# A decoder block on one core: row sums of the attention weights by one product per chunk, context loaded during the MLP, first roots from statistics

**Profiler page.** The page is one execution under the profiler, slowest core; times in us unless marked ns, Lnnn a source line. Parts: engine busy times, 40 slices in busy tenths (PEclk is TensorE's granted clock), DMA queues, the critical chain, the costliest instruction groups (busy, mean ns, idle before and its releaser), DMA issues. The chain is left out here.

```text
span 1357.6 us, 19294 instructions
## 1 busy us (share of the span) xinstructions
PE 1210.2 (89%) x6430; PEld 1005.4 (74%) x6430; DVE 913.8 (67%) x2006; ACT 638.1 (47%) x1084; POOL 259.9 (19%) x324
## 2 busy tenths in 40 slices
PE   7968997699999999999999999999647999999950
PEld 5437894478777777877777787777547999999950
DVE  4645545788855668875557987466765777777747
ACT  4334534354443335443344444343315777777743
POOL 3016001200000000000000000000024666666623
PEclk8868997799999999999999999999657999999985
DMA  5000005000000000000000000060741111111143
GB/s 199 1 0 11 22 17 183 0 1 1 1 0 0 1 0 1 1 1 0 1 1 0 1 1 1 1 247 1 247 157 32 44 43 46 43 43 43 42 145 126
DMA packets 33378, 57.86 MB, mean 43 GB/s; under 512 B 3550, under 2 KB 24480, under 8 KB 32928
## 3 DMA queue, kind: packets, MB, share of 16 engines
q1 hardware_dynamic: 27664, 42.59, 8.9%
q0 software_dynamic: 4416, 12.06, 2.9%
q10 hardware_dynamic: 1232, 2.36, 0.5%
HBM read 44.68 MB, written 12.32 MB: 42 GB/s over the span
## 5 line engine op out<-in xcount | busy, mean ns | idle before, releaser
L714 POOL TENSOR_TENSOR x_E_rest<-x_E_rest 128x512 f32<-128x512 f32 x12 | 15.6, 1298 | 669.5 <-ACT x_E_rest L708 669.5
L75 PE MATMUL x_psum<-x_sn_lo,x_kq_hi 128*128 128x512 f32 (+1 forms) x312 | 126.5, 405 | 10.8 <-PEq L1170 9.3
L75 PE MATMUL x_psum<-x_p_lo,x_v_hi 128*128 128x512 f32 (+1 forms) x312 | 128.3, 411 | 5.2 <-DVE x_p_lo L905 5.2
L76 PE MATMUL x_psum<-x_sn_hi,x_kq_lo 128*128 128x512 f32 (+1 forms) x312 | 123.5, 396 | 0.0
L76 PE MATMUL x_psum<-x_p_hi,x_v_lo 128*128 128x512 f32 (+1 forms) x312 | 123.5, 396 | 0.0
L77 PE MATMUL x_psum<-x_p_hi,x_v_hi 128*128 128x512 f32 (+1 forms) x312 | 123.4, 396 | 0.0
L77 PE MATMUL x_psum<-x_sn_hi,x_kq_hi 128*128 128x512 f32 (+1 forms) x312 | 122.9, 394 | 0.0
L75 PE MATMUL e_bank<-e_w_lo,e_g_hi 128*128 128x256 f32 x368 | 107.5, 292 | 0.1
L75 PE MATMUL e_bank<-e_xT_lo,e_w_hi 128*128 128x256 f32 x368 | 105.4, 286 | 1.5 <-DVE e_xT_lo L1777 1.4
L837 ACT ACTIVATE x_e<-x_e,x_inv 128x1024 f32<-128x1024 f32 (+1 forms) x39 | 45.0, 1153 | 129.7 <-DVE x_inv L922 129.6
L76 PE MATMUL e_bank<-e_xT_hi,e_w_lo 128*128 128x256 f32 x368 | 105.1, 286 | 0.0
(11 more groups left out here) (381 smaller groups left out, 3259.2 us busy)
## 6 DMA issues: line engine op xcount, KB each, us to landing
w<-in_w SPq DMA_DIRECT2D x16, 1024.0 KB, 12.5
w<-scratch_results SPq DMA_DIRECT2D x8, 512.0 KB, 7.8
sT<-in_xT ACTq DMA_DIRECT2D x4, 512.0 KB, 12.2
a_x<-in_x SPq DMA_DIRECT2D x4, 512.0 KB, 7.9
scratch_x<-a_h SPq DMA_DIRECT2D x4, 512.0 KB, 2.6
r_x<-scratch_x SPq DMA_DIRECT2D x4, 512.0 KB, 5.5
scratch_x<-r_x SPq DMA_DIRECT2D x1, 2048.0 KB, 12.1
w<-scratch_x SPq DMA_DIRECT2D x1, 2048.0 KB, 8.1
```

Source lines behind the costliest of these rows:

```text
L75: pe.matmul(out, w_hi, x_lo, start=start, stop=False)
L76: pe.matmul(out, w_lo, x_hi, start=False, stop=False)
L714: pool.tensor_tensor(sq[:, 0], sq[:, 0], sq[:, 1], ALU.add).then_inc(sum_ok, 1)
```

**Timings so far.**

| what | us |
|---|---|
| median of 3 runs (lowest, highest) | 1352.5 (1349.87, 1355.73) |
| the profiled execution, its span | 1359.38, 1357.6 |
| TensorE busy, VectorE busy, ScalarE busy, GpSimd busy | 1210.2, 913.8, 638.1, 259.9 |
| last product of the MLP starts; preparation's first work; first scores | 204.10; 212.47; 257.69 |
| TensorE without work ahead of the first scores | 9.30 |
| row sums, first pass (32 products of one column) | 385.41 to 397.4 |
| `x_rw` with epsilon, its reciprocal | 0.17, 0.25 |
| four diagonals (`x_E_first<-ident,x_rw`), each chunk | 0.87 |
| scaling of one chunk's updates (`x_e<-x_e,x_psum`) | 1.22 |
| first gate product of the first pass | 418.09 |

**Computes.**

```python
def rmsnorm(x, w): return x * rsqrt(mean(x * x, -1) + 1e-6) * w
Pn = rmsnorm(P, input_norm_w)              # P: the context, 1601 rows
k_proj, v_proj = Pn @ Wk.T, Pn @ Wv.T
for _ in range(3):
    q = rmsnorm(slots, slot_norm_w) @ Wq.T
    attn = softmax(q @ k_proj.T / 16, axis=-2)            # over the slots
    attn = attn / (sum(attn, axis=-1) + 1e-6)             # over the context
    slots = gru_cell(attn @ v_proj, slots, wi, wh, bi, bh)
```

**Patch.** Per pass, the 32 products that sum `acc` over partitions into columns, their inverse, its diagonals and the four broadcasts are gone. Instead one product per chunk, `ones` by `acc` (128x512), gives the sums on all partitions in banks 4 to 7, and VectorE inverts each bank into SBUF (`row_inv`). The epsilon goes into the first term of `acc`. The context's transpose and Wk, Wq, Wv are loaded behind the MLP's weights, into the top of SBUF. The reciprocal roots of the slots' squares for the first pass come from the layer norm's variances, in 14 steps at the end of the MLP block, and all four chunks are spread and split in the preparation, none in the first pass.

```diff
             sp.dma_start(rows[:], io["mlp_b2"].partition_broadcast(P)).then_inc(ld_b, 16)
+            early = shared["early"]
+            for name in ("wk", "wq", "wv", "cxT"):
+                sp.dma_start(early[name][:], io["y_" + name]).then_inc(shared["ld_early"], 16)
+            sp.dma_start(early["cols"][:], io["x_cols"]).then_inc(shared["ld_early"], 16)
             sp.wait_ge(consts, 1)
...
                 last.then_inc(x1_ok, 1)
+
+            k.step(v.tensor_tensor(ss[:], rs[:], rs[:], ALU.mult))
+            k.step(v.tensor_tensor(ss[:], ss[:], mv[:, :, 1], ALU.mult))
+            k.step(v.tensor_scalar(ss[:], ss[:], EPS_RMS, None, ALU.add))
+            rsqrt_steps(v, k, shared["slot_rs"][:], ss[:], tmp[:, 0:NT])
 
...
                 tiles = slice(c * TPC, (c + 1) * TPC)
-                v.wait_ge(stat_mm, g + 1)
+                v.wait_ge(stat_mm, g - NC + 1)
                 k.step(v.tensor_scalar(st[:, 0, tiles], bank[4 + c % 2][:, 0:TPC], 1.0 / D, EPS_RMS, ALU.mult, ALU.add))
                 rsqrt_steps(v, k, st[:, 1, tiles], st[:, 0, tiles], st[:, 2, tiles])
-                if self.reused(c):
+                self.spread(v, st[:, 1], g, c)
+
+            def spread(self, v, values, g, c):
+                if g >= 2:
                     v.wait_ge(bc_mm, g - 1)
-                factors(v, self.diag, st[:, 1], c % 2, diag_ok, range(c * TPC, (c + 1) * TPC))
...
-        row_diag = [E_first[:, 0, chunk(i)] for i in range(2)]
+        row_inv = [E_first[:, i // 2, chunk(i % 2)] for i in range(NC)]
...
-                act.wait_ge(s_ok, it * GH + 1)
-                norm.squares(act, it * NC + LAST, LAST)
-                slots_hi(act, LAST)
-                norm.keep(act, it * NC + LAST, LAST)
+                if it > 0:
+                    act.wait_ge(s_ok, it * GH)
+                    norm.squares(act, it * NC + LAST, LAST)
+                    slots_hi(act, LAST)
+                    norm.keep(act, it * NC + LAST, LAST)
...
-                            v.tensor_scalar(total, src, inv[0:n, m, 2:3], None, ALU.mult).then_inc(acc_ok, 1)
+                            v.tensor_scalar(total, src, inv[0:n, m, 2:3], EPS_RMS / P, ALU.mult, ALU.add).then_inc(acc_ok, 1)
                         else:
...
-                slots_lo(v, it * NC + LAST, LAST)
+                if it > 0:
+                    slots_lo(v, it * NC + LAST, LAST)
                 scale(0, 2)
                 scale(1, 0)
-                norm.rms(v, k, it * NC + LAST, LAST)
+                if it > 0:
+                    norm.rms(v, k, it * NC + LAST, LAST)
                 scale(1, 1)
...
                     v.wait_ge(U_ok, it * NC + c + 1)
-                    v.wait_ge(rbc_mm, it * NC + c + 1)
-                    v.tensor_tensor(U[c], U[c], bc(bank[4 + c], 1, DH), ALU.mult).then_inc(u_ok, 1)
+                    v.wait_ge(row_inv_ok, it * NC + c + 1)
+                    v.tensor_tensor(U[c], U[c], bc(row_inv[c], 1, DH), ALU.mult).then_inc(u_ok, 1)
 
                 for m in range(1, MT):
                     weights_lo(MT + m)
                     if m == 1:
                         add_weights(MT - 1)
-                    if m == 8:
-
-                        v.wait_ge(row_mm, it + 1)
-                        k.step(v.tensor_scalar(rw[:], bank[4][:, 0:NT], EPS_RMS, None, ALU.add))
-                        k.step(v.reciprocal(rw[:], rw[:]))
                     if 8 <= m < 8 + NC:
-                        c = m - 8
-                        if c >= 2:
-                            v.wait_ge(rbc_mm, it * NC + c - 1)
-                        factors(v, row_diag, rw, c % 2, rdiag_ok, range(c * TPC, (c + 1) * TPC))
+                        v.wait_ge(row_mm, it * NC + m - 7)
+                        v.reciprocal(row_inv[m - 8], bank[m - 4]).then_inc(row_inv_ok, 1)
...
                 for i, (m, c) in enumerate(multiplied):
                     score(m, c)
-                    if (m, c) == (1, 1):
+                    if (m, c) == (1, 1) and it > 0:
                         norm.square_sums(pe, it * NC + LAST, LAST)
-                    if (m, c) == (0, 3):
+                    if (m, c) == (0, 3) and it > 0:
                         norm.broadcast(pe, it * NC + LAST, LAST)
                     if c == LAST and m >= 2:
...
 
-                def row_broadcast(c):
-                    pe.wait_ge(rdiag_ok, it * NC + c + 1)
-                    pe.matmul(bank[4 + c], ones[:], row_diag[c % 2], start=True, stop=True).then_inc(rbc_mm, 1)
...
                         pe.wait_ge(U_ok, it * NC + 2)
                     if 3 <= m < 3 + NC:
-                        for t in range((m - 3) * TPC, (m - 2) * TPC):
-                            last = pe.matmul(bank[4][:, t:t + 1], acc[:, t * P:(t + 1) * P], ones[:, 0:1], start=True, stop=True)
-                        if m == 2 + NC:
-                            last.then_inc(row_mm, 1)
-                    if m >= 9:
-                        row_broadcast(m - 9)
+                        c = m - 3
+                        pe.matmul(bank[4 + c], ones[:], acc[:, chunk(c)], start=True, stop=True).then_inc(row_mm, 1)
...
         @block.sync
         def _(sp):
-            for t, name in ((wq, "Wq"), (wk, "Wk"), (wv, "Wv")):
-                sp.dma_start(t[:], io[name].rearrange("(c p) f -> p c f", p=P)).then_inc(ld_w, 16)
-            sp.dma_start(cols[:], io["x_cols"]).then_inc(ld_w, 16)
-            sp.dma_start(cxT[:], io["ctxT"].rearrange("(c p) t -> p c t", p=P)).then_inc(ld_cT, 16)
...
         def _(act):
 
-            norm.squares(act, 0, 0)
-            norm.squares(act, 1, 1)
             slots_hi(act, 0)
-            norm.squares(act, 2, 2)
             slots_hi(act, 1)
...
             norm.keep(act, 2, 2)
             keys_hi(3)
+            slots_hi(act, 3)
+            norm.keep(act, 3, 3)
             for i in range(4, len(keys)):
...
             k = Chain(v, vchain)
             v.memset(cx[:, FULL], 0.0).then_inc(zeroed, 1)
-            v.memset(st[:], 0.0).then_inc(s_ok, 1)
-            v.wait_ge(s_ok, 1)
-
-            norm.rms(v, k, 0, 0)
-            norm.rms(v, k, 1, 1)
-            v.wait_ge(ld_w, 64)
...
+            norm.spread(v, slot_rs, 0, 0)
+            norm.spread(v, slot_rs, 1, 1)
+            v.wait_ge(ld_early, 80)
             for h in range(DH):
...
-            norm.rms(v, k, 2, 2)
             keys_lo(0)
+            norm.spread(v, slot_rs, 2, 2)
             slots_lo(v, 1, 1)
             keys_lo(1)
             keys_lo(2)
+            norm.spread(v, slot_rs, 3, 3)
             slots_lo(v, 2, 2)
             keys_lo(3)
+            slots_lo(v, 3, 3)
             v.wait_ge(squares, MT)
...
         @block.tensor
         def _(pe):
-            norm.square_sums(pe, 0, 0)
-            norm.square_sums(pe, 1, 1)
...
-            pe.wait_ge(ld_w, 64)
+            pe.wait_ge(ld_early, 80)
             for h in range(DH):
                 for k in range(DH):
                     last = pe.matmul(bank[h][:, 0:D], wk[:, k, h * P:(h + 1) * P], wq[:, k], start=(k == 0), stop=(k == DH - 1))
                 last.then_inc(wkq_mm, 1)
             norm.broadcast(pe, 0, 0)
-            norm.square_sums(pe, 2, 2)
+            norm.broadcast(pe, 1, 1)
             pe.wait_ge(wkq_ok, DH)
-            pe.wait_ge(ld_cT, 16)
             for i, (h, c) in enumerate(keys):
-                if i == 1 or i == 3:
-                    norm.broadcast(pe, (i + 1) // 2, (i + 1) // 2)
+                if i == 4 or i == 6:
+                    norm.broadcast(pe, i // 2, i // 2)
                 n = min(CH, M - c * CH)
                 if i >= DEEP:
                     pe.wait_ge(kq_lo_ok, i - DEEP + 1)
...
         shared["loaded"] = [ctx.enter_context(nc.semaphore(f"loaded{c}")) for c in range(NC)]
+        shared["slot_rs"] = sb("slot_rs", [P, NT])
+        shapes = {"cxT": [P, DH, M], "wk": [P, DH, D], "wq": [P, DH, D], "wv": [P, DH, D], "cols": [P, 2 * DH]}
+        above, early = 229344, {}
+        for name, shape in shapes.items():
+            above = (above - math.prod(shape[1:]) * 4) // 32 * 32
+            early[name] = nc.alloc_sbuf_tensor_at("y_" + name, shape, F32, offset=above)
+        shared["early"], shared["ld_early"] = early, ctx.enter_context(nc.semaphore("ld_early"))
         decay_attention_and_mlp(nc, io, shared)
...
```

More of the change, by code:

```diff
@@ L1 @@
+import math
 from contextlib import ExitStack
@@ L636, in cross_attention @@
     G = 3 * D
-    V_STEPS, v_steps = NC * (1 + RSQRT_STEPS) + MT + 2 + NC * DH * 2, []
+    V_STEPS = [(NC - (it == 0)) * (1 + RSQRT_STEPS) + MT + NC * DH * 2 for it in range(ITERS)]
+    v_steps = []
     with ExitStack() as ctx:
@@ L695, in cross_attention, with __init__ @@
         class SlotNorm:
[L699 to L703, removed]
+            def __init__(self, sq, diag):
+                self.sq, self.diag = sq, diag
             def squares(self, act, g, c):
-                if self.reused(c):
-                    act.wait_ge(stat_mm, g - 1)
```

(64 more changed lines are left out.)

**Outcome.** The kernel now needs 0.93% more time.

The kernel takes 1367.07 us (median of 4 runs, 1362.88 to 1371.81) against 1354.12 us before (4 runs, 1349.87 to 1357.56): 13.0 us more, a ratio of 1.0093 with a 95% interval of 1.006 to 1.0126, which is 8 to 17 us. The span of the profiled execution is 1361.4 us.

A forecast was written before the change was run, and what follows sets the result against it. TensorE was taken to set the pace late in each pass's updates, held up by VectorE's long reciprocals: +14.4 (waits) + 0.3 (roots) - 4 (preparation) - 2.3 (first pass) = +8.4 us, so 1361 us, range 1352 to 1371.

The forecast's parts named there:

- The reciprocal's length: VectorE's row-sum inversion: about 6.3 ns per further element, so 3.36 us for 512 elements, four in each pass.
- The rival case of the prediction: Long reciprocals on VectorE take about 1 ns an element, giving about 1335 us; chance of faster by over 0.5%: 0.10.
- The waits of TensorE: Late updates of each pass: reciprocals delay the low parts TensorE needs, 4.8 us later per pass, 14.4 us in three.
- the clock: TensorE in the second half of each pass's updates: granted clock 1.00 with no idle time before the change.
- the last update: TensorE's product for m = 12, at the end of each pass's updates, takes 2.6 to 2.8 us.
- The gains elsewhere: Outside the row sums: 4 us less in the preparation and 2.3 us less in the first pass.
- The preparation: Ahead of the first scores: keys start 6 to 7 us earlier, fourth-chunk work takes some back, 4 us counted.
- The work of the fourth chunk of slots: A spread and two splits, moved ahead of the v rows in the preparation, take back 2 to 3 us.
- The first pass: Loses square sums and a broadcast on TensorE, with a wait: 2.3 us less.
- the reciprocal roots moved to the end of the MLP: 14 short steps hide behind the store of the last rows but for 0.3 us.

**Why the prediction was right, and which term it left out.**

The forecast was 1361 us, slower, because twelve long reciprocals, four in each pass, would hold TensorE up; the kernel took 1367 us against 1354 us. The main cause of the loss is those reciprocals: with each of them replaced by a copy of the same 128x512 values (the inversion left out) the kernel took 1339.4 us, 28 us less than as changed.

- **The reciprocal's length, read from small ones, was right.** From 164, 253 and 366 ns for 1, 16 and 34 elements the prediction took about 6.3 ns an element and 3.36 us for 512; they measured 3.35 us. A copy of the same shape takes 0.68 us. The rival case of the prediction, a length like that of a copy, was priced at 1335 us by four broadcasts less in each pass, some 4 us; with the copies the passes were 2.5 us shorter each than with the old broadcasts (2.5, 2.6 and 2.6 us). The Trainium skill ("VectorE: DVE Perf Modes", First, the fixed hardware budget) says that the reciprocal is an iterative divide with a repeat count of 8; the traces agree that it costs several times a plain pass, though six times rather than eight: copies of 2 and 512 elements took 157 and 683 ns, 1.03 ns an element, against the reciprocal's 6.2 to 6.3 ns.
- **The waits of TensorE were right in kind and somewhat too high.** TensorE multiplies with the low parts of the weights, which VectorE makes, and the reciprocals stand between them. The prediction laid five low parts, four reciprocals and one scaling end to end on VectorE and had the last low part ready 21.0 us after the start of the first of the five; it was ready after 19.9 us, as each recorded length runs about 0.1 us into the next operation. It priced this at 4.8 us a pass, 14.4 us in all. With TensorE's clock kept up by extra products, the three passes were 11.7 us longer than with the old row sums put back in the changed kernel.
- **The term that was left out: the clock.** The prediction found TensorE's clock at 1.00 in this part of the pass and had it wait, and its sum gave no term, and no reason for none, to what the waits do to the clock; it counted the last update at 2.6 to 2.8 us. In the first pass TensorE waited 0.47, 1.31, 1.31 and 2.49 us between the updates, and at the end of the last wait, at about 400.7 us, the granted clock fell from 1.00 to 0.50 and came back at about 411 us. The last update, 3.1 us long at full clock, ran 5.5 us, and the gates started at half clock as well. The second pass was the same; in the third the clock fell behind the last update and only the gates were slow. With five products that nobody reads put into the waits of each pass the clock stayed at 1.00 and the kernel took 1357.3 us, 9.8 us less than as changed (9.2 us by the traces). The Trainium skill ("TensorE: Matmul & The Clock Gate", Part 1) says that the clock is throttled by default and that activity releases it; this run agrees, since useless work alone kept the clock at 1.00.
- **The gains elsewhere were real, and larger than counted.** With the old row sums put back, everything else changed, the kernel took 1348.2 us against 1355.3 us. The preparation (keys and context rows, ahead of the first scores) became 7.1 us shorter where 4 were counted: from the start of that block, the keys start 7.4 us earlier where 6 to 7 were counted, and the low part of the third keys comes 8.9 us earlier. The work of the fourth chunk of slots, moved in here from the first pass, takes back only 1.9 us ahead of the context's roots, not 2 to 3. The first pass became 3.2 us shorter where 2.3 were counted. Which of the early loads and the early roots brings how much of the 7.1 us was not tried.
- **The sum.** By the traces: +11.7 us of waits, +9.2 of clock, -7.1 of preparation, -3.2 in the first pass, +0.2 for the reciprocal roots moved to the end of the MLP (the next block starts 3.4 us after the last scaled row instead of 3.2): +10.8 us, against 13.0 measured with an interval of 8 to 17. The prediction had +14.4, 0, -4, -2.3, +0.3: +8.4 us. So the closeness of 1361 to 1367 us is in part luck: the 9.2 us left out were partly made up by waits 2.7 us too long and gains 4.0 us too small.
- **Where the room was.** Before the change VectorE was busy 67% of the span. In a step of the updates that has row-sum products behind it, 3.7 us long, it was idle for 2.4 us, and in one without, 2.8 us long, for 1.5 us. The reciprocals of 3.35 us stood in steps of the second kind and would fit into neither. With the reciprocals halved to 1.75 us and begun three steps earlier the kernel took 1344.9 us, 10 us less than before the change, with 42.0 us of reciprocals instead of 40.2: in the longer steps VectorE kept 0.7 us of idle time, and in the shorter ones low part and half just filled the 2.8 us. What the shorter pieces and what the earlier start brought was not tried apart.

**What to carry to other kernels.**

Replacing many small operations by one wide one moves work to where it is done 512 elements wide, and a reciprocal costs some 6.2 ns for each of them: invert before the spread, as the kernel before did, or cut the inversion into pieces that fit the engine's idle time per step. Price a new wait of TensorE twice, once as the wait and once as the clock behind it; here the clock cost 9.2 us beside 16.7 us of waits. An engine's idle share says nothing of whether a piece fits; the idle time between two operations that others wait for does.

**What the runs showed of the hardware that was not expected.**

Extra products made the kernel faster: fifteen of them, put into waits, took 1367.1 us to 1357.3 us by keeping the granted clock at 1.00.

A step on 13 elements, which takes 0.17 us elsewhere, took 3.36 us in the preparation, while GpSimd subtracted 128x1536 elements (timelines of VectorE and GpSimd, after the change):

```profile
229.18 3.36 DVE L70 TENSOR_TENSOR y_tmp<-y_tmp,y_ss 128x13 f32<-128x13 f32 x1
...
229.08 3.42 POOL L1179 TENSOR_TENSOR x_wh_lo<-y_whT,x_wh_hi 128x1536 fp32r<-128x1536 f32 x1 [110.19 <-ACT x_wh_hi L1215]
```

The step ends with GpSimd's operation. Before the change that operation, from 243.28 us on and 3.61 us long, fell on the scaling of the v rows, which took 6.75 us instead of 3.50. So both kernels seem to pay some 3.3 us; no run moved the operation away to show it. The Trainium skill ("SBUF — State Buffer", SBUF: two separate sides) says that VectorE's operations with two SBUF inputs and GpSimd's share a pair of ports that one of them holds for its whole operation; this row agrees.
